# Graph layers on one core: positions and tails made inside the last edge chunk, and PSUM operands in the two node stages

## The edit

The tail stage is gone as a stage of its own. Its degree part (`counts`) is placed in the last edge chunk, between the one-hot part (`front`) and the part that waits for gathered rows (`back`); its tail part (`tails`) follows the last chunk in the same block. In the attention node stage all masks are made at the start and kept in SBUF, several results (`near`, the residual sums, `ex`, `den`, `stat`) lie in PSUM, `y` is made from `z` and not from `xs`, and TensorE's loop is unrolled. In the last node stage `valid` is copied to PSUM and the residual is built in place in the PSUM tile of the carries. In the second sweep the first two index stagings stand ahead of the memsets.

```diff
+                    def counts():
+                        dve.wait_ge(hist_done, 1)
+                        nc.vector.tensor_copy(moved[0:LO, 0, :], hist_s[:, 1, :])
+                        nc.vector.tensor_copy(moved[LO:P, 1, :], hist_d[:, 0, :]).then_inc(moved_ready, 1)
...
+                        dve.wait_ge(moved_in, 32)
+                        nc.vector.tensor_scalar(valid[:, :], count_d[:, :], 1.0, None, ALU.min).then_inc(counted, 1)
+                        dve.wait_ge(count_mm, 1)
+                        plan.then(nc.vector.tensor_copy(total[:, :], ps_all))
+                        plan.then(nc.vector.tensor_tensor_scan(before[:, :], ones[:, 0:NB], total[:, :], 0.0, ALU.mult, ALU.add))
...
+                    def tails():
+                        nc.vector.tensor_copy(tail[:, 0:W], run[:, :, G])
+                        plan.then(nc.vector.tensor_copy(tail[:, W:RW], mx[:, G:G + 1]))
+                        nc.vector.tensor_copy(wide[:, 1, :], tail[:, W:RW].to_broadcast([P, P])).then_inc(tail_ready, 1)
+                        dve.wait_ge(tail_mm, 1)
+                        plan.then(nc.vector.tensor_scalar(group[:, :], ps_wide[:, 0, :], key[:, 0:1], None, ALU.is_equal))
...
+                        nc.vector.tensor_scalar(tail[:, 0:W], tail[:, 0:W], small[:, 1:2], None, ALU.mult)
...
-                    chunk(CHUNKS - 1, 0, PAIRS)
-
-                    dve.wait_ge(hist_done, 1)
...
+                    front(CHUNKS - 1)
+                    counts()
+                    back(CHUNKS - 1, 0, PAIRS)
+                    tails()
...
-        tail_stage(nc, sb, ps, sem, dst_sb, head_next, iota_row, iota_col, ident, count_d, count_s,
-                   node_end, valid, key, tail)
```

The attention node stage:

```diff
+        ex = ps_t[1][:, 3, 0:2 * PB].rearrange("p (k b) -> p k b", k=2)
+        den = ps_t[1][:, 3, 2 * PB:3 * PB]
+        stat = ps_o[1][:, 1, GB * D:GB * D + 4 * PB].rearrange("p (k b) -> p k b", k=4)
+        near = in_banks(ps_c, RW)
...
+                for i in range(pairs):
+                    nc.vector.tensor_scalar(mask[:, i, :], iota_row[:, :], shifted[:, i:i + 1], None, ALU.is_equal).then_inc(mask_ready, 1)
...
-                    nc.vector.tensor_tensor(rows[:, :, 0:W], rows[:, :, 0:W], wide_of(ex[:, 0, :], W), ALU.mult)
+                    nc.vector.tensor_tensor(near[:, :, :, 0:W], by_group(rows[:, :, 0:W]), wide_by_group(ex[:, 0, :], W), ALU.mult)
...
-                    link.then(nc.vector.tensor_tensor(z[:, :, :], part[:, 0, :, :], part[:, 1, :, :], ALU.add))
-                    link.then(nc.vector.tensor_tensor(z[:, :, :], z[:, :, :], xs[:, at, :], ALU.add))
+                    left, right = in_banks(ps_o[0], D), in_banks(ps_o[1], D)
+                    nc.vector.tensor_tensor(left, left, by_group(part[:, 0, :, :]), ALU.max)
+                    link.then(nc.vector.tensor_tensor(by_group(part[:, 1, :, :]), right, by_group(part[:, 1, :, :]), ALU.max))
+                    link.then(nc.vector.tensor_tensor(left, left, by_group(part[:, 1, :, :]), ALU.add))
+                    link.then(nc.vector.tensor_tensor(by_group(z[:, :, :]), left, by_group(xs[:, at, :]), ALU.add))
...
+                    link.then(nc.vector.tensor_tensor(stat[:, 1, :], stat[:, 3, :], count_s[:, at], ALU.mult))
...
-                    nc.vector.tensor_tensor(y[:, k, :, :], xs[:, at, :], wide_of(count_s[:, at]), ALU.mult).then_inc(y_ready, 1)
+                    nc.vector.tensor_tensor(y[:, k, :, :], z[:, :, :], wide_of(stat[:, 1, :]), ALU.mult).then_inc(y_ready, 1)
...
+                        if k and s and later(i):
+                            pe.wait_ge(y_ready, i)
...
-                with pe.Fori(1, pairs - 1) as i:
+                for i in range(1, pairs - 1):
                     turn(i)
```

The last node stage, and the start of the second sweep:

```diff
+                link.then(nc.vector.tensor_copy(ps_valid[:, :], valid[:, :]))
...
-                    link.then(nc.vector.tensor_tensor(z[:, s, :, :], rows[:, s, :, :], wide_of(valid[:, at]), ALU.mult))
+                    link.then(nc.vector.tensor_tensor(z[:, s, :, :], rows[:, s, :, :], wide_of(ps_valid[:, at]), ALU.mult))
...
+                    zp = ps_c[s][:, :, :]
+                    link.then(nc.vector.tensor_tensor(zp, z[:, s, :, :], zp, ALU.add))
+                    link.then(nc.vector.tensor_tensor(zp, zp, wide_of(count_d[:, at]), ALU.mult))
+                    link.then(nc.vector.tensor_tensor(zp, zp, xs[:, at, :], ALU.add))
...
+                    stage(0, 0)
+                    stage(1, 1)
                     nc.vector.memset(keep[:, :, :], 0.0).then_inc(init_done, 1)
                     nc.vector.memset(add[:, :, :], 0.0).then_inc(init_done, 1)
                     link.then(nc.vector.memset(run[:, :, :], 0.0))
-                    stage(0, 0)
-                    stage(1, 1)
```

More of the change, by code:

```diff
@@ L51, in then @@
         self.engine.wait_ge(self.sem, self.base + self.n)
[L54 to L125, removed]
@@ L155, in attention_nodes @@
         rows = sb(c, "rows_n", [P, PB, RW])
-        mask = sb(c, "mask_n", [P, PB * P])
-        shifted = sb(c, "shifted_n", [P, 1])
+        mask = sb(c, "mask_n", [P, GROUPS // 2, PB * P])
+        shifted = sb(c, "shifted_n", [P, GROUPS // 2])
         carry = sb(c, "carry_n", [P, PB, RW])
@@ L236, in _ @@
                 link.then(nc.vector.tensor_scalar(no_edge[:, :], valid[:, :], -1.0, 1.0, ALU.mult, ALU.add))
[L237 to L243, removed]
+                for i in range(pairs):
+                    last = nc.vector.tensor_scalar(shifted[:, i:i + 1], key[:, :], float(-i * PB * P), None, ALU.add)
+                link.then(last)
+                assert link.n == SETUP
+                for i in range(pairs):
+                    nc.vector.tensor_scalar(mask[:, i, :], iota_row[:, :], shifted[:, i:i + 1], None, ALU.is_equal).then_inc(mask_ready, 1)
                 def maxima(i):
@@ L259, in neighbours @@
                     link.then(nc.vector.tensor_tensor(ex[:, 0, :], ex[:, 0, :], valid[:, at], ALU.mult))
-                    nc.vector.tensor_tensor(rows[:, :, 0:W], rows[:, :, 0:W], wide_of(ex[:, 0, :], W), ALU.mult)
+                    nc.vector.tensor_tensor(near[:, :, :, 0:W], by_group(rows[:, :, 0:W]), wide_by_group(ex[:, 0, :], W), ALU.mult)
                     link.then(nc.vector.tensor_tensor(carry[:, :, 0:W], carry[:, :, 0:W], wide_of(ex[:, 1, :], W), ALU.mult))
[L262 to L267, removed]
+                    link.then(nc.vector.tensor_tensor(by_group(carry[:, :, 0:W]), by_group(carry[:, :, 0:W]), near[:, :, :, 0:W], ALU.add))
+                    link.then(nc.vector.tensor_tensor(den, carry[:, :, D], no_edge[:, at], ALU.add))
+                    link.then(nc.vector.reciprocal(den, den))
+                    link.then(nc.vector.tensor_tensor(near[:, :, :, 0:D], by_group(carry[:, :, 0:D]), wide_by_group(den, D), ALU.mult))
+                    nc.vector.tensor_tensor(by_group(both[:, :, 0, :]), by_group(xs[:, at, :]), near[:, :, :, 0:D], ALU.add)
+                    nc.vector.tensor_tensor(by_group(both[:, :, 1, :]), by_group(xs[:, at, :]), near[:, :, :, 0:D], ALU.mult).then_inc(both_ready, 1)
                 def residual(i):
@@ L290, in normed, with turn @@
                     link.then(nc.vector.reciprocal(stat[:, 3, :], stat[:, 2, :]))
-                    link.then(nc.vector.tensor_tensor(xs[:, at, :], z[:, :, :], wide_of(stat[:, 3, :]), ALU.mult))
+                    link.then(nc.vector.tensor_tensor(stat[:, 1, :], stat[:, 3, :], count_s[:, at], ALU.mult))
+                    nc.vector.tensor_tensor(xs[:, at, :], z[:, :, :], wide_of(stat[:, 3, :]), ALU.mult)
                     if later(uses):
                         dve.wait_ge(y_out[k], 16 * uses)
-                    nc.vector.tensor_tensor(y[:, k, :, :], xs[:, at, :], wide_of(count_s[:, at]), ALU.mult).then_inc(y_ready, 1)
-                def turn(i, k, uses, front, back, last=False):
-                    link.at(SETUP if not back else SETUP + FRONT + (FRONT + BACK) * (i - 1) - (not front))
+                    nc.vector.tensor_tensor(y[:, k, :, :], z[:, :, :], wide_of(stat[:, 1, :]), ALU.mult).then_inc(y_ready, 1)
+                def turn(i, k, uses, front, back):
+                    link.at(SETUP if not back else SETUP + FRONT + (FRONT + BACK) * (i - 1))
                     if front:
@@ L302, in turn @@
                         neighbours(i)
-                    if front and not last:
-                        masks(i + 1)
                     if back:
@@ L308, in turn @@
                         normed(i - 1, k, uses)
-                    assert link.n == (FRONT - last) * front + BACK * back, link.n
-                masks(0)
-                assert link.n == SETUP
+                    assert link.n == FRONT * front + BACK * back, link.n
                 turn(0, 0, 0, True, False)
@@ L319, in _ @@
                 turn(pairs - 2, 0, pairs // 2 - 1, True, True)
-                turn(pairs - 1, 1, pairs // 2 - 1, True, True, last=True)
```

(83 more changed lines are left out.)

27 lines of the change are left out of this document (10 added, 17 removed).

## What the kernel has to compute

```python
h_proj = jnp.einsum('nd,rde->rne', h, relation_weight)      # 32 relations
t_r, h_r = h_proj[etype, src], h_proj[etype, dst]
att = jnp.sum(t_r * jnp.tanh(h_r + efeat), axis=-1)
att_exp = jnp.exp(att - segment_max(att, dst)[dst])
a = att_exp / segment_sum(att_exp, dst)[dst]
h_nb = segment_sum(h[src] * a[:, None], dst)
out0 = leaky_relu((h + h_nb) @ res_w1.T, 0.01) + leaky_relu(h * h_nb @ res_w2.T, 0.01)
x = layernorm(x + out0)
# second layer: mean over in-edges, with sources divided by their out-degree
rst = segment_sum((x / out_deg[:, None])[src], dst) / in_deg[:, None]
x = layernorm(x + rst)
```

## Where the time went without the edit

| what | value |
| --- | --- |
| median of three runs | 14047.93 us (14041.32 to 14051.0) |
| profiled execution, its own time | 14051.19 us |
| span of its profile | 14049.0 us |
| POOL (GpSimd) busy | 10226.9 us (73%) |
| DVE (VectorE) busy | 4531.4 us (32%) |
| ACT (ScalarE) busy | 2198.8 us (16%) |
| PE (TensorE) busy | 1360.1 us (10%) |
| first edge sweep's gathers, L844 and L847 | 6250, 6696.9 us busy |
| second edge sweep's gathers, L1031 | 3125, 3234.4 us busy |

### One profiled run, no edit

The page is one execution under the profiler, slowest core; times in us unless marked ns, Lnnn a source line. Parts: engine busy times, 40 slices in busy tenths (PEclk is TensorE's granted clock), DMA queues, the critical chain, the costliest instruction groups (busy, mean ns, idle before and its releaser), DMA issues. The chain is left out here.

```text
span 14049.0 us, 35682 instructions
## 1 busy us (share of the span) xinstructions
PE 1360.1 (10%) x4902; PEld 710.2 (5%) x4902; DVE 4531.4 (32%) x4241; ACT 2198.8 (16%) x1796; POOL 10226.9 (73%) x9773
## 2 busy tenths in 40 slices
PE   7300000000000000000000000040000000000001
PEld 3100000000000000000000000030000000000001
DVE  3344444444444444444444444451111111111113
ACT  3211111111111111111111111122222222222221
POOL 1477777777777777777777777757777777777775
PEclk9755555555555555555555555555555555555555
DMA  9622222222222222222222222211111111111111
GB/s 407 238 60 59 59 59 59 59 59 59 59 59 59 59 59 59 59 59 59 59 59 59 59 59 59 59 37 46 47 47 48 48 47 47 47 47 47 47 47 40
DMA packets 405955, 947.86 MB, mean 67 GB/s; under 512 B 188772, under 2 KB 191876, under 8 KB 393012
## 3 DMA queue, kind: packets, MB, share of 16 engines
q0 software_dynamic: 306272, 416.74, 13.7%
q1 hardware_dynamic: 63668, 322.96, 6.0%
q10 hardware_dynamic: 36000, 208.02, 3.7%
HBM read 527.08 MB, written 419.93 MB: 67 GB/s over the span
## 5 line engine op out<-in xcount | busy, mean ns | idle before, releaser
L847 POOL DMA_INDIRECT gd<-table,idx_d x3125 | 3451.3, 1104 | 969.1 <-issue 969.1
L1031 POOL DMA_INDIRECT gy<-ytab,idx x3125 | 3234.4, 1035 | 1162.5 <-issue 1111.6
L844 POOL DMA_INDIRECT gs<-table,idx_s x3125 | 3245.6, 1039 | 1084.6 <-issue 1056.2
L997 PE MATMUL banks<-hi,lo 128*128 128x392 bf16 x3125 | 801.0, 435 | 7906.3 <-issue 7625.5
L1064 DVE TENSOR_TENSOR_SCAN run<-keep,add 128x1664 f32<-128x1664 f32 x125 | 452.9, 3624 | 3448.1 <-ACT keep L1088 3361.9
L907 DVE TENSOR_TENSOR banks<-banks,gd 128x1600 f32<-128x1600 f32 x125 | 229.1, 1833 | 3733.8 <-DMA gd<-table,idx_d 3733.8
L896 DVE TENSOR_TENSOR hi<-banks,digit 128x9800 bf16<-128x9800 f32 x125 | 1294.4, 10355 | 0.0
L965 ACT ACTIVATE banks<-banks 128x1600 f32<-128x1600 f32 x125 | 186.0, 1488 | 6285.6 <-DVE banks L907 4791.5
L1086 ACT COPY add<-gy 128x1600 f32<-128x1600 f32 x125 | 400.4, 3203 | 2925.1 <-DMA gy<-ytab,idx 2925.1
L896 DVE TENSOR_TENSOR lo<-banks,digit 128x3200 bf16<-128x3200 f32 x125 | 436.5, 3492 | 1148.6 <-issue 729.2
L997 PEld LDWEIGHTS banks<-hi,lo 128*128 128x128 bf16 x3125 | 381.1, 126 | 8326.3 <-issue 7954.5
(11 more groups left out here) (179 smaller groups left out, 2408.3 us busy)
## 6 DMA issues: line engine op xcount, KB each, us to landing
table<-rows SPq DMA_DIRECT2D x98, 2048.0 KB, 14.1
sums<-rowbuf ACTq DMA_DIRECT2D x125, 825.0 KB
ef<-in_edge_attr_dram SPq DMA_DIRECT2D x125, 800.0 KB
sums<-rowbuf ACTq DMA_DIRECT2D x125, 800.0 KB
gs<-table,idx_s POOLq DMA_INDIRECT x3125
gd<-table,idx_d POOLq DMA_INDIRECT x3125
gy<-ytab,idx POOLq DMA_INDIRECT x3125
ytab<-y SPq DMA_DIRECT2D x7, 448.0 KB
```

Of the source, the lines that this page charges most:

```text
L844: pool.indirect_dma_start(out=gs[:, s, g, :], out_offset=None, in_=table, in_offset=bass.IndirectOffsetOnAxis(ap=idx_s[:, s, g:g + 1], axi ...
L847: pool.indirect_dma_start(out=gd[:, s, g, :], out_offset=None, in_=table_half, in_offset=bass.IndirectOffsetOnAxis(ap=idx_d[:, s, g:g + 1] ...
L997: last = nc.tensor.matmul(hist, lo[:, 2 * g:2 * g + 2, :].rearrange("p e l -> p (e l)"), hi[:, 2 * g:2 * g + 2, :].rearrange("p e h -> p ( ...
L1031: pool.indirect_dma_start(out=gy[:, s, g, :], out_offset=None, in_=ytab, in_offset=bass.IndirectOffsetOnAxis(ap=idx[:, s, g:g + 1], axis=0 ...
```

## Measured

New time over old: 1.0016, so close to no change.

| what | before | after |
| --- | --- | --- |
| median | 14047.32 us | 14069.94 us |
| runs | 32, from 14039.51 to 14052.53 us | 32, from 14055.07 to 14086.73 us |
| profiled execution, its own time | 14051.19 us | 14055.41 us |
| span of its profile | 14049.0 us | 14053.6 us |

The ratio is 1.0016, with a 95% interval from 1.0011 to 1.0022: the change costs 22.6 us. The table's median of before is that of the runs made beside the ones of after. Two more things are to be read from it. The runs of after spread over 32 us, those of before over 13. And the profiled execution of after is among its fastest, so its trace shows only a part of what the median lost.

What follows compares the result with a forecast made beforehand. Two edge sweeps, bound by GpSimd's pace of issuing indirect gathers, fill nearly all of 14047.93 us and stay unchanged. Seams and node stages win 12 + 5 + 2 + 4 = 23 us, giving 14025 us, range 14002 to 14041.

Steps and rivals of the forecast that it cites:

- the attention node stage: Node stage between the sweeps: about 6 us lost at the start, mask savings and fewer gather collisions after; net 2 us won.
- gathers collide less: Attention node stage: GpSimd's gathers collide less in the turns, counted as a gain within the net 2 us won.
- The first seam: End of the edge sweep: counts and positions fall into the wait for the last gathers, only tails follow; 12 us won.
- the histogram's wait of 9.6 us: First seam: a pause before the histogram's copy that might appear again ahead of the tails, or vanish.
- the 9 to 16 us: First seam: 9 us won if the pause before the histogram's copy returns ahead of the tails, 16 if it vanishes.
- The second seam: Start of the second sweep: indices staged ahead of three memsets, so the first gather comes earlier; 5 us won.
- The last node stage: Stage after the second sweep: 72.9 us of unnamed waits before the addition from PSUM mostly stay; freer gathers win 4 us.
- The prediction's other side: Unnamed waits grow by 45 us from longer code and TensorE's unrolled loop, ending at about 14070; no separate chance given.
- The masks up front: Attention node stage: seven masks before the first gathers lose about 6 us; five turns lose a mask, 6.7 us.

## Review

### Why the prediction was wrong

The forecast was 14025 us, 22 us faster; measured were 14069.94 us, 22.6 us slower than 14047.32. Of its four terms, two had the wrong sign.

**The main cause: the attention node stage, about +23 us, forecast at -2.** The step that failed was to count freer gathers as a gain and to leave TensorE's semaphores out of the sum. With that stage alone as it was before, the kernel took 14046.91 us instead of 14069.94, 3.0 below the kernel before on the same chip. With only its operands back in SBUF it took 14056.57, 1.2 us above the kernel before on the same chip. The chain that costs the time can be read in one turn. VectorE's large instructions with an operand in PSUM no longer get in the way of GpSimd, so each gather takes 0.94 us and follows the last after 0.30 us; in the kernel before, three gathers of a turn took 1.86, 1.31 and 2.19 us beside VectorE instructions on SBUF alone. Under the unbroken gathers TensorE's semaphore for the second transposes comes late: they end at 9369.36 us by the trace's model, and the semaphore moves at 9374.25. ScalarE has that copy in front of the squares, so VectorE waits 6.05 us for the squares instead of 1.01, ScalarE stages the next indices late, and GpSimd, which had become faster, stands still for them 8.5 us at the most and 34.6 us in all, against 11.5 before. The stage took 204.8 us in the profile of after, and 206.7, 213.8 and 224.5 us in three other profiles with the same stage, against 193.0 before. The lateness differs between these profiles, and this is a possible reason why the runs of after spread over 32 us. It is not shown: with the masks made one by one beside PSUM operands the semaphores were later still (up to 9.3 us), and the runs lay within 9 us.

That the pauses matter, and not PSUM itself, was shown by putting pauses between the gathers with all operands still in PSUM: two memsets of 0.54 us for every seven gathers. All semaphores of the transposes were prompt again, the stage took 200.7 us, and the kernel was 4.4 us above before instead of 22.6 (the intervals of the two ratios overlap, so the timelines are the stronger evidence). The prediction counted "gathers collide less" as a gain. The gathers did collide less, 95.4 us of busy time for the stage's 98 gathers instead of 111.4; but GpSimd was not what set the length of a turn. ScalarE's and VectorE's chain through TensorE's semaphores was, and beside the gathers that collisions had stretched those semaphores had been prompt.

The Trainium skill, "SBUF — State Buffer", section "SBUF: two separate sides", says that VectorE and GpSimd share one pair of ports, that a GpSimd instruction, or a VectorE instruction in a two-port mode or with two inputs in SBUF (this one only against a GpSimd instruction that reads SBUF), holds it as an exclusive lock, and that GpSimd cannot write the descriptors of its DMAs while a VectorE instruction in a two-port mode runs. The trace agrees with it as far as it goes: gathers of up to 2.19 us beside instructions on SBUF alone, 0.94 us beside those with an operand in PSUM. By that rule alone the change should have been a gain in this stage.

**The first seam: +13.4 us, forecast at -12.** The prediction let the counts fall into the wait for the last gathers and took the histogram's wait of 9.6 us as a pause of that length wherever the counts are put. This step failed. The 9.6 us were the end of a wait of some 50 us that runs beside the last chunk: TensorE's last product ends at 9230.9, and its semaphore moves at 9281.0. Before, VectorE did the whole last chunk in that time. With the counts in front of the rows' part of the chunk, VectorE waits for 53.05 us with rows at hand since about 9255, and the scans end at 9301.9 instead of 9271.0. With the counts moved behind the scans alone, the node stage started at 9294.6 instead of 9310.3. With 5 histogram products instead of 25 in the last chunk, the semaphore came 0.01 us after the last product and the stage started at 9281.8. That is 15.1 us before the 9296.9 of the kernel before, within the 9 to 16 us that the prediction had named: its arithmetic holds for a prompt semaphore. With 25 products and the last chunk's 50 gathers left out, the semaphore was as prompt. So gathers beside the products are needed for the delay. That a long batch is needed too is not shown: in the kernel with 5 histogram products, the two small products of the counts, 5 us later and beside the same gathers, had their semaphore 6.7 us late.

The Trainium skill, "Perfetto Trace Analysis", section "Tensor Engine Instruction (MATMUL, LD_WEIGHTS)", says that the end of a TensorE instruction in a profile is an estimate from its size, and that the semaphore is sent after PSUM has acknowledged the writes. The trace agrees that the two are different times: the gap was 0.01 to 50 us here. The late semaphore also outlasts the gathers: after the change it moved 23 us after the last row had landed, with no engine and no DMA busy in the 22 us before.

**The second seam: -5 us, as forecast.** The first gather of the second sweep comes 4.9 us after the last `y` instead of 10.4.

**The last node stage: about -10 us, forecast at -4.** The direction was right. The profile of after has 169.5 us there and those of the eight experiments, all with the new stage, 172.1 to 179.7 us, against 184.2 in the one profile of before, and the waits in front of the addition from PSUM fell from 72.9 to 57.9 us. The prediction could put these waits down to nothing; they are late semaphores of TensorE as well. Before, 12 of the 14 in the stage came 2 to 40 us after the modelled end of their products, and after the change 8 of 14. No run isolated this term.

**What was missed though nearly named.** The prediction's other side was that waits with no named releaser grow by 45 us, because code gets longer and TensorE's loop is unrolled, with an end at 14070. The kind of wait was right, the reason was not, and that the time fits to 0.1 us is luck: with the stage of before and the loop unrolled the kernel took 14052.5 us, 2.9 below the kernel before. Its weight was wrong too. The trace of before showed the same kind of wait three times, 9.63 us at the histogram, some 9 us in every edge chunk, 72.9 us in the last node stage, each of them VectorE waiting for TensorE beside GpSimd's gathers or soon after them. Such waits should have been traced to the semaphore's time before an instruction was put in front of one.

**The masks up front** were forecast to cost as much as they save. They save: made one in each turn beside PSUM operands, the stage took 232.4 us and the kernel 14087.0. There each mask stretched one gather in its turn, to 1.2 to 1.7 us, and the semaphores were late all the same, so one stretched gather in a turn is not enough to keep them prompt. Why they cost more than up front was not taken apart; possibly one more instruction on VectorE shifts its work against the late semaphores.

**What stays open.** Why a semaphore of TensorE is late while GpSimd gathers without a break is not settled. The runs show when it happens (gathers beside the products in the edge sweep; gathers without pauses in the node stage) and what makes it go away, but not which unit holds it back, nor why it goes on after the last gather. Because the ends of products are modelled, they also do not tell a late semaphore from products that in truth ran late. Whether the number of products or their moment matters is open too.

### What to carry to other kernels

Where a wait in front of a read of TensorE's result has no named releaser, compare the time at which the semaphore moves with the modelled end of the product, and look at what GpSimd does meanwhile and did shortly before; put all work that does not need the result ahead of that wait, never behind it. Speeding up an engine that does not set the length of a turn can cost time when it takes pauses away that another engine's signals lived on: first ask whose wait ends last in a turn. And when the runs of a kernel spread more than those of its base, its profiled execution may be a good one, so time it before a cause is sized from the trace.

### What the runs showed of the hardware

- At the end of the edge sweep TensorE's semaphore for the histogram came 45 to 50 us after the modelled end of the last product when 25 products had run beside indirect gathers, in each of the eight profiles with such a batch; after the change that was 23 us after the last gathered row had landed. It came 0.01 us after the end with no gathers beside the 25 products, and with 5 products; but there the semaphore of the next two products, at the same gathers, came 6.7 us late.
- In the last node stage of the kernel before, a semaphore came 40.3 us after the modelled end of its products and 11 us after the last of 28 gathers that followed each other at 0.30 us.
- In the node stage, with gathers of 0.94 us at 0.30 us from each other, the semaphore of 7 transposes came 1.5 to 5.2 us late in 8 of 14 cases; with 0.54 us memsets between the gathers ScalarE read all 14 results 0.04 us after the modelled end.
- Five fetches of 16 KB of TensorE's code, about 1 us each, cost nothing beside two.
